# A Macaron block on one core: five of eight duos split on POOL, global keys loaded once per batch, and matmuls without a reader in the second router

### Which function is being tuned?

```python
def ffn(x, Wr, W1, W2):                      # 8 experts, top 2, capacity
    probs = softmax(x @ Wr)
    topk_probs, topk_experts = top_k(probs, 2)
    for e in range(8):
        xe = x[idx_of_e]
        y = y.at[idx_of_e].add(gate_of_e[:, None] * (relu(xe @ W1[e]) @ W2[e]))
    return y

def attn(h, Wqkv, bqkv, Wout, bout, Wg, bg): # 16 heads of 16
    q, k, v = split(h @ Wqkv + bqkv)
    local = softmax(where(abs(i - j) <= 64, q @ k.T / 4, -inf)) @ v
    glob = softmax(q @ k[:64].T / 4) @ v[:64]
    gate = sigmoid(h @ Wg + bg)
    return ((1 - gate) * local + gate * glob) @ Wout + bout

x = hidden_states                            # (4, 2048, 256) float32
x = x + 0.5 * ffn(layernorm(x), Wr, W1, W2)
x = x + attn(layernorm(x), Wqkv, bqkv, Wout, bout, Wg, bg)
x = x + 0.5 * ffn(layernorm(x), Wr, W1, W2)
```

### Which lines change?

Three things change. In attention the choice of the engine for the split has a period of eight duos instead of two, and five of the eight go to POOL, the last pair with both duos. The global keys and values are loaded only on the first turn of a batch, and on the other turns SyncE raises the semaphores by the same amount; the two loads of the padding row become one. In the routers TensorE's first waits are moved to where each value is first used, and in the second router TensorE issues matmuls of 512 columns whose results nobody reads: 40 before the first group and 8 before each group's transposes.

```diff
--- before.py
+++ after.py
@@ -145,6 +145,7 @@
 
 
 CHOOSE_LINKS, ENTER_LINKS = 12, 4
+STIR_FIRST, STIR = 40, 8
 X_BUFS, XN_BUFS, W_BUFS, ROOT_BUFS = 4, 2, 3, 4
 
 
@@ -497,13 +498,8 @@
 
         @block.tensor
         def _(pe):
-            pe.wait_ge(wr_in, 16)
-            pe.wait_ge(ordered, ORDER_LINKS)
             if first_time:
                 pe.wait_ge(const_set, CONST_LINKS)
-            else:
-                pe.wait_ge(start, 4)
-                pe.wait_ge(wout_lo, 1)
 
             def turn_attention(g):
                 b = g % X_BUFS
@@ -517,6 +513,9 @@
                 ins.then_inc(at_turned, 1)
 
             def project(g):
+                if g == 0:
+                    pe.wait_ge(start, 4)
+                    pe.wait_ge(wout_lo, 1)
                 pe.wait_ge(at_lo, g + 1)
                 if g > 0:
                     pe.wait_ge(x_ready, g)
@@ -530,11 +529,18 @@
                                             start=False, stop=(k == KD - 1 and ah == 1))
                 ins.then_inc(projected, 1)
 
+            def stir(out, times):
+
+                for _ in range(times):
+                    pe.matmul(out, c["w1"][:, 0, 0, 0:P], c["w1"][:, 0, 0, 0:GTOK], start=True, stop=True)
+
             def turn(g):
-                pe.wait_ge(xn_ready, g + 1)
                 if g > 0:
                     pe.wait_ge(kept0, g)
                     pe.wait_ge(kept1, g)
+                if not first_time:
+                    stir(psT[0][:, :], STIR)
+                pe.wait_ge(xn_ready, g + 1)
                 for j in range(GROUP):
                     for k in range(KD):
                         ins = pe.transpose(psT[k][:, j * P:(j + 1) * P], xn[g % XN_BUFS][:, j, k * P:(k + 1) * P],
@@ -542,6 +548,8 @@
                 ins.then_inc(turned, 1)
 
             def score(g):
+                if g == 0:
+                    pe.wait_ge(wr_in, 16)
                 pe.wait_ge(kept0, g + 1)
                 pe.wait_ge(kept1, g + 1)
                 if g >= 2:
@@ -556,6 +564,8 @@
             def places(g):
 
                 b = g % 2
+                if g == 0:
+                    pe.wait_ge(ordered, ORDER_LINKS)
                 pe.wait_ge(chosen_ready, g + 1)
                 out = psR[b][:, 64:64 + GROUP * EXPERTS].rearrange("p (j e) -> p j e", j=GROUP)
 
@@ -573,6 +583,8 @@
                 ins.then_inc(places_ready, 1)
 
             def step(g):
+                if not first_time and g == -4:
+                    stir(psA[0][:, :], STIR_FIRST)
                 if not first_time and exists(g + 4):
                     turn_attention(g + 4)
                 if exists(g + 2):
@@ -1512,11 +1524,12 @@
     DUOS_S = TILES_S * PAIRS // 2
     BODY = 2 * DUOS_S
     TURNS = SPANS // 2
+    TURNS_B = TURNS // BATCH
     AHEAD = 10
     PARTS = 3
     DUOS_T = PAIRS // 2
     BY_DVE, BY_POOL = 0, 1
-    SPLIT_BY = (BY_DVE, BY_POOL)
+    SPLIT_BY = (BY_DVE, BY_POOL, BY_DVE, BY_POOL, BY_DVE, BY_POOL, BY_POOL, BY_POOL)
     q = [m.sb(f"q{b}", [P, PAIRS, TILES_S, 2, QT], FP16) for b in two]
     k = [m.sb(f"k{b}", [P, PAIRS, SPAN_K + N_GLOBAL], FP16) for b in two]
     v0 = [m.sb(f"v0{b}", [P, TILES_S + 1, VROW], FP16) for b in two]
@@ -1552,7 +1565,7 @@
     inverted, shared = both("inverted"), both("shared")
     turned, kept, split, p_hi = both("turned"), both("kept"), both("split"), m.sem("p_hi")
     taken, added = both("taken"), both("added")
-    Q_LOADS, K_LOADS, V_LOADS = 2 * 2 * TILES_S, 2 * (3 * 2 + 1), 2 + 2 * 2
+    Q_LOADS, K_LOADS, V_LOADS = 2 * 2 * TILES_S, 2 * 3 * 2 + 1, 2 + 2 * 2
 
     def duo(i, s):
         return i + s // BODY, s % BODY
@@ -1650,7 +1663,7 @@
             ks = scratch["ks"].rearrange("(r a n) t -> a n r t", a=2, n=2 * HD)
             vs = scratch["vs"]
 
-            def load_keys(i, b):
+            def load_keys(i, b, new_batch=True):
                 tok, first, at, global_keys = places(i, b)
                 n = 0
                 for a in two:
@@ -1659,14 +1672,16 @@
                                      (slice(QT * a + 2 * HD, QT * a + 3 * HD), slice(1, 2 * HD, 2))):
                         sp.dma_start(k[b][rows, :, 0:SPAN_K], ks[a][of, :, bass.ds(first, SPAN_K)]
                                      ).then_inc(k_in[b], 16)
-                        sp.dma_start(k[b][rows, :, SPAN_K:SPAN_K + N_GLOBAL],
-                                     ks[a][of, :, bass.ds(global_keys, N_GLOBAL)]).then_inc(k_in[b], 16)
+                        if new_batch:
+                            sp.dma_start(k[b][rows, :, SPAN_K:SPAN_K + N_GLOBAL],
+                                         ks[a][of, :, bass.ds(global_keys, N_GLOBAL)]).then_inc(k_in[b], 16)
                         n += 2
-                    r0 = QT * a + PARTS * HD
-                    sp.dma_start(k[b][r0:r0 + 1, :, 0:SPAN_K],
-                                 scratch["padk"][0:1, bass.ds(at, SPAN_K)].unsqueeze(1).to_broadcast(
-                                     [1, PAIRS, SPAN_K])).then_inc(k_in[b], 16)
-                    n += 1
+                sp.dma_start(k[b][PARTS * HD:P:QT, :, 0:SPAN_K],
+                             scratch["padk"][0:1, bass.ds(at, SPAN_K)].unsqueeze(1).to_broadcast(
+                                 [2, PAIRS, SPAN_K])).then_inc(k_in[b], 16)
+                n += 1
+                if not new_batch:
+                    sp.sem_inc(k_in[b], 16 * 2 * 3)
                 assert n == K_LOADS, n
 
             def load_queries(i, b):
@@ -1678,7 +1693,7 @@
                             sp.dma_start(q[b][rows, :, t, a, :], qs[a][of, :, bass.ds(tok + QT * t, QT)]
                                          ).then_inc(q_in[b], 16)
 
-            def load_values(i, b):
+            def load_values(i, b, new_batch=True):
 
                 tok, first, _, global_keys = places(i, b)
                 for t in two:
@@ -1691,7 +1706,11 @@
                     sp.dma_start(v1[b][rows, :, cols],
                                  vs[bass.ds(first + (1 - u) * P, SPAN), cols].rearrange("(t p) n -> p t n", p=QT)
                                  ).then_inc(v_in[b], 16)
-                    sp.dma_start(vg[b][rows, cols], vs[bass.ds(global_keys, N_GLOBAL), cols]).then_inc(v_in[b], 16)
+                    if new_batch:
+                        sp.dma_start(vg[b][rows, cols], vs[bass.ds(global_keys, N_GLOBAL), cols]
+                                     ).then_inc(v_in[b], 16)
+                if not new_batch:
+                    sp.sem_inc(v_in[b], 16 * 2)
 
             def load_gate(i, b):
                 tok = places(i, b)[0]
@@ -1720,18 +1739,23 @@
             load_values(0, 1)
             for b in two:
                 load_gate(0, b)
-            with sp.Fori(0, TURNS - 1) as i:
+            def turn_over(i, new_batch):
                 for b in two:
-
                     sp.wait_ge(scored[3], use(i, DUOS_S * (b + 1) - 1, 4) + 1)
                     sp.nop(nofuse=True)
-                    load_keys(i + 1, b)
+                    load_keys(i + 1, b, new_batch)
                     load_queries(i + 1, b)
                     sp.wait_ge(used[3], use(i, DUOS_S * (b + 1) - 1, 4) + 1)
                     sp.nop(nofuse=True)
-                    load_values(i + 1, b)
+                    load_values(i + 1, b, new_batch)
                     store(i, b)
                     load_gate(i + 1, b)
+
+            with sp.Fori(0, BATCH - 1) as j:
+                for n in range(TURNS_B):
+                    turn_over(j * TURNS_B + n, n == TURNS_B - 1)
+            for n in range(TURNS_B - 1):
+                turn_over((BATCH - 1) * TURNS_B + n, False)
             for b in two:
                 store(TURNS - 1, b)
             for b in two:
```

### What did one profiled run look like?

The page is one execution under the profiler, slowest core; times in us unless marked ns, Lnnn a source line. Parts: engine busy times, 40 slices in busy tenths (PEclk is TensorE's granted clock), DMA queues, the critical chain, the costliest instruction groups (busy, mean ns, idle before and its releaser), DMA issues. The chain is left out here.

```text
span 3130.0 us, 87280 instructions
## 1 busy us (share of the span) xinstructions
PE 2601.5 (83%) x27048; PEld 2252.9 (72%) x27049; DVE 1709.4 (55%) x4938; ACT 1566.1 (50%) x3496; POOL 1634.6 (52%) x1804
## 2 busy tenths in 40 slices
PE   4429999999995783888888888858857999999998
PEld 4428999999995452777777777746546999999997
DVE  7752333333332783999999999946663333333332
ACT  4314444444442563888788888833213444444443
POOL 6874444444443342666666666634673444444444
PEclk9999999999998897999999999977758999999999
DMA  8412333333333684344444344424412333333332
GB/s 274 169 39 43 49 48 49 49 48 49 49 48 61 163 205 111 75 93 92 93 92 93 92 93 92 92 83 156 163 63 36 51 48 48 49 49 48 51 48 46
DMA packets 455351, 258.22 MB, mean 82 GB/s; under 512 B 273624, under 2 KB 432985, under 8 KB 455003
## 3 DMA queue, kind: packets, MB, share of 16 engines
q1 hardware_dynamic: 394458, 184.16, 23.2%
q0 software_dynamic: 60800, 72.93, 14.1%
HBM read 166.33 MB, written 98.97 MB: 85 GB/s over the span
## 5 line engine op out<-in xcount | busy, mean ns | idle before, releaser
L1136 DVE SCALAR_TENSOR_TENSOR ffn_hT<-ffn_psH,ffn_hT 128x512 f16<-128x512 f32 x544 | 376.2, 692 | 1012.3 <-ACT ffn_hT L1098 1012.3
L1042 PE MATMUL ffn_psH<-ffn_xT,const_w 128*128 128x256 f16 x6528 | 739.8, 274 | 2.6 <-DVE ffn_xT L1129 1.6
L1056 PE MATMUL ffn_psY<-const_w,ffn_hT 128*128 x6528 | 734.9, 273 | 0.0
L1042 PEld LDWEIGHTS ffn_psH<-ffn_xT,const_w 128*128 x6528 | 640.8, 98 | 79.7 <-issue 3.4
L1056 PEld LDWEIGHTS ffn_psY<-const_w,ffn_hT 128*128 128x128 f16 x6528 | 638.8, 98 | 72.3
L1098 ACT ACTIVATE ffn_hT<-ffn_psH 128x512 f16<-128x512 f32 x544 | 324.9, 597 | 237.6 <-PE ffn_psH L1042 237.6
L1109 ACT ACTIVATE ffn_y<-ffn_psY,ffn_entry 128x256 f32<-128x256 f32 x272 | 114.2, 471 | 625.2 <-PE ffn_psY L1056 619.8
L1836 ACT ACTIVATE att_prob<-att_psS,att_shift 128x192 f32<-128x192 f32 x1024 | 347.6, 424 | 124.8 <-DVE att_probG L1892 124.5
L1772 PE MATMUL att_psT<-const_ident,att_prob 128*128 128x128 f32 x1536 | 277.7, 292 | 124.5 <-DVE att_probT L1899 122.2
L414 POOL DMA_INDIRECT scratch_list<-route_entry,route_slot_i x256 | 267.0, 1043 | 119.9 <-issue 80.6
L1620 POOL CAST att_probT<-att_prob 128x512 f16<-128x512 f32 x256 | 156.0, 609 | 308.2 <-ACT att_prob L1827 308.2
(11 more groups left out here) (182 smaller groups left out, 4347.6 us busy)
## 6 DMA issues: line engine op xcount, KB each, us to landing
att_k<-scratch_ks SPq DMA_DIRECT2D x192, 96.0 KB
route_w<-in_L_ffn_W SPq DMA_DIRECT2D x16, 1024.0 KB, 6.4
att_v<-scratch_vs SPq DMA_DIRECT2D x32, 408.0 KB, 3.3
scratch_vs<-qkv_vrow SPq DMA_DIRECT2D x16, 544.0 KB, 4.7
att_v<-scratch_vs SPq DMA_DIRECT2D x32, 272.0 KB, 3.7
att_v<-scratch_vs SPq DMA_DIRECT2D x64, 136.0 KB, 3.4
route_x<-in_L_attn_hidden_states SPq DMA_DIRECT2D x16, 512.0 KB, 7.3
scratch_acc<-in_L_attn_hidden_states SPq DMA_DIRECT2D x16, 512.0 KB, 8.0
```

The source lines that it names most:

```text
L1042: ins = pe.matmul(psH[f2][:, f * SLOTS:(f + 1) * SLOTS], w1[:, wh, k * FFN + col:k * FFN + col + P], xT[b][xh][:, k, :], start=(k == 0 and ...
L1056: ins = pe.matmul(psY[b][:, h * D:(h + 1) * D], hT[b][hh][:, f, h * P:(h + 1) * P], w2[:, wh, f * D:(f + 1) * D], start=(f == 0 and (wh, h ...
L1136: dve.scalar_tensor_tensor(hT[b][1][:, 2 * f2:2 * f2 + 2, :].rearrange("p f n -> p (f n)"), psH[f2][:, :], 0.0, hT[b][0][:, 2 * f2:2 * f2 ...
```

### How long did it take before?

| | before |
|---|---|
| median of 3 runs | 3130.72 us (3130.5 to 3140.18) |
| the profiled execution | 3131.81 us, span 3130.0 us |
| busy PE / DVE / ACT / POOL, share of the span | 83% / 55% / 50% / 52% |
| granted TensorE clock, mean | 0.94 |
| attention | from about 1240 to 2080 us |
| second router | from about 2080 to 2350 us |

### What was predicted before the run?

The prediction took VectorE to bound attention and TensorE's low clock to slow the second router. It summed 38 (split) + 4 (loads) + 18 (clock) = 60 us saved, for 3070 us, between 3036 and 3112.

### Did it help?

Change in run time: -2.8%.

After the change the kernel takes 3045.85 us (median of 4 runs, 3041.09 to 3048.62) against 3130.61 us before (median of 4 runs): a ratio of 0.9724, 95% interval 0.9698 to 0.9751, or about 85 us less. The profiled execution has a span of 3043.6 us (before: 3130.0 us).

What follows compares the result with a forecast made beforehand.

Steps and rivals of the forecast that it cites:

- Attention is bound by VectorE, so taking 64 splits from it saves 38 of 44 us: Attention: VectorE, busy 94 of 100 us, sheds 64 x 0.682 = 44 us of splits, of which 38 us count.
- The loads: VectorE hardly feels them, 4 us: Attention: cutting loads of global keys and values, for which TensorE waits 29 us in 500, saves 4 us.
- POOL will keep up, although the fourth pair has two splits in a row: Attention: a quarter more splits lift POOL from 62 to under 78 of 100 us; it should keep up on average.
- The clock will rise in part: 18 us in the second router: Second router: TensorE's clock of 0.66 rises only in part, saving 18 us; full clock would give 27 us in 16 groups.
- If the clock doesn't move and POOL's double split gives the gain back, 3183 us: Other side, second router and attention: readerless matmuls cost 52 us in full, attention's gain is lost; slower had chance 0.05.
- 16 x 3.2: Second router: full cost of the readerless matmuls at the unchanged clock, 3.2 us a group, given as 52 us.

### Why was the prediction right in the total and wrong about attention?

The measured time, 3045.85 us, lies in the range of 3036 to 3112 us; the forecast was 3070 us, a saving of 60 us where 85 us came. The main cause of the outcome is one that the prediction did not have: before the change SyncE, which issues the loads of attention, was the limit there. It issued 40 transfers in each half of a turn (16 duos), 26.0 us without a pause of as much as 0.9 us, and 16 turns x 2 halves x 26.0 = 832 us is nearly all of the 847 us of attention. With nine issues fewer and lighter work on VectorE, attention took 793 us, 54.0 us less; the second router, through the clock, gave 29.6 us. That the total came out in the range is partly luck: the account of attention was wrong, and it took the loads, counted as 4 us, to let the split count at all.

- **"Attention is bound by VectorE, so taking 64 splits from it saves 38 of 44 us": the step that failed.** With the new split alone, attention took 846.1 us and the kernel 3132.42 us, a ratio of 0.9999 (0.9986 to 1.0013). VectorE's 94 busy us in 100 looked like a limit, but with less work it only waited more: its idle time went from 27 to 45 us in 500, the part of it spent waiting for TensorE's scores and transposes from 13 to 28 us, and TensorE's own wait for queries, which SyncE had issued late, from 29.1 to 42.7 us. One such wait shows how it reaches VectorE: TensorE stood 2.3 us for queries until 1542.7 us, its granted clock was 0.50 (1.2 GHz) from 1543.3 to 1547.3 us where it had been 1.00 from 1535.3 to 1539.3 us, and VectorE then stood 1.6 us for a transpose until 1547.0 us. A busy share of 94% and the limit itself are not the same thing: SyncE's issuing isn't counted in the busy shares at all. The two limits lay close, though: with the loads cut and the split as before, a half of a turn took 25.1 us, which is then VectorE's pace.
- **"The loads: VectorE hardly feels them, 4 us": mis-sized by the same mistake.** With the new loads alone the kernel took 3099.82 us, 33 us less, 27.9 us of it in attention. The row was there to be read: TensorE's wait of 29 us in 500 came 19 times, once in each half of a turn, which is what a late producer on a fixed period looks like. The prediction took it for a wait for the loads that are cut; it is for the queries, which are not cut and which SyncE issues behind those loads. With loads and split together attention fell by 54.0 us, so on top of the loads the split is worth 54.0 - 27.9 = 26 us, where 38 were counted, and without them nothing. What keeps it from 38 was not tested.
- **It is the number of issues and not the bytes.** With the removed loads put back at one row each, attention took 845.3 us again, with the splits still moved. The 16 DMA engines were busy 0.41 of the time from 1400 to 1900 us, before and after. The Trainium skill, "DMA: Bandwidth & Descriptors", section "Issuing engines are not separate DMA queues", says that the sequencer's time to start a DMA is usually small beside the DMA itself. Here each issue was smaller than its transfer (0.3 to 0.7 us for most loads, against a median of 1.8 us from the issue of a query load to its landing), but not small in sum: 40 in a row set the pace. That these rows are the sequencer's time, without the movement of the data, is what "Perfetto Trace Analysis", section "DMA Instruction — HWDGE (DVE, Sync)", of the Trainium skill states. In keeping with it, the rows got no shorter where a load of 16 KB was cut to one row of 1 KB (0.64 to 0.74 us).
- **"POOL will keep up, although the fourth pair has two splits in a row": right.** POOL went to 81 busy us in 100, a little over the 78 forecast, as attention itself got shorter. Two splits in a row may cost a little: TensorE waits 26.4 us in 500 for POOL's splits, where it hardly waited before.
- **"The clock will rise in part: 18 us in the second router": right mechanism, too small.** The stage fell by 29.6 us. The granted clock went to 0.94 to 1.00 in its middle, nearly all at the full level of 2.4 GHz, where before it was 0.66 to 0.77, a mix of both levels (2.4 and 1.2 GHz); so the step that was too small is the clock's rise "only in part". A projection matmul went from 0.203 to 0.144 us, VectorE's wait for a group's projection from 3.0 to 0.9 us, 2.1 x 16 = 33 us, about what the stage gained. The projections' own 24 x 0.059 = 1.4 us a group make 23 us of that; the rest was not separated. Without any readerless matmul the stage took 274.3 us, with only the 40 at its start 266.7 us; so it needs the 8 in each group, and whether the 40 add to them was not tested. Their own 35.7/16 = 2.2 us a group went mostly, as predicted, into TensorE's wait for VectorE, which fell from 29.2 to 7.2 us, 1.5 us a group.
- **"If the clock doesn't move and POOL's double split gives the gain back, 3183 us": did not come.** The clock moved, and attention gained 54 us in spite of TensorE's new waits for POOL. (The forecast's 16 x 3.2 is 51 us, not 52.)

The first scores came 3.8 us earlier. From SyncE's first load of keys to the first scores it took 18.3 us before and 17.5 us after, and 18.5 us with the removed loads put back at one row each, where the first set of loads differs from that of the kernel after only in the padding row, which takes two transfers again. So 0.8 us go with the merged padding load; the other 3.0 us lie ahead of that first load, and their cause stays open (with the new loads alone, where nothing ahead of attention was changed, 1.6 us).

### What carries over to other kernels?

Before calling the busiest compute engine the limit, read the order of time of the engine that issues the transfers: if it never waits and its period is that of the loop, it's the limit, whatever the busy shares say, and, as here, work taken from a compute engine is worth nothing until issues are taken away. A wait for a load that comes once per period is the sign to look for. And where TensorE stands idle in each step and its clock is a mix of two levels, matmuls without a reader in that idle time can pay, if every step has them.

### What did the runs show of the hardware that was not expected?

- The time that SyncE takes to issue a transfer did not follow its size here: a median of 0.58 us both for 96 KB of keys and for 16 rows of global keys (16 KB), and 0.68 us for one row (1 KB); 0.72 us for one padding row, 0.58 us for both in one transfer. Only global values took less when cut down: 0.56 us for 34 KB, 0.40 us for one row (0.5 KB).
- Forty matmuls ahead of the second router did not keep the granted clock up, with TensorE waiting 1.6 us in each group after them: it was 0.72 from 2065 to 2095 us, where it was 1.00 with the 8 in each group too, and 0.54 to 0.86 later. With the eight in each group it stayed between 0.94 and 1.00 from 2065 to 2215 us.
